# Every second numerator of a scan on VectorE in place of GpSimd, and another order of TensorE's sums

### What does this kernel compute?

```python
def _ssm_scan(u, W_x, W_dt, b_dt, A_log, D_param):
    ...
    dt = jax.nn.softplus(dt @ W_dt + b_dt)
    A = -jnp.exp(A_log)
    log_dA = jnp.einsum('bld,dn->bldn', dt, A)
    dB_u = jnp.einsum('bld,bln->bldn', dt, B_mat) * u[..., None]
    log_decay = jnp.cumsum(log_dA, axis=1)
    decay = jnp.exp(log_decay)
    h = decay * jnp.cumsum(dB_u / (decay + 1e-12), axis=1)
    y = jnp.einsum('bldn,bln->bld', h, C_mat)
    return y + u * D_param
...
y = y1 + y2 + y3 + y4      # the four directions
```

### Which lines change?

- The numerators of odd units are made by VectorE, after the first scan of the unit before and ahead of the weighing. VectorE waits there for the row of B, for `NUMT` of two units ago, and for GpSimd's first two products of the running unit. The numerators of even units stay on GpSimd.
- TensorE adds the weighed rows of the last unit after the four sums of a unit, and no more after the first.
- VectorE copies a finished block out of PSUM one unit later, since the last weighed rows are added later.

```diff
@@ GpSimd
-                        if k == 1 and u + 1 < UNITS:
+                        if k == 1 and u + 1 < UNITS and (u + 1) % 2 == 0:
                             numerator(u + 1)
@@ VectorE
+                def numerator(u):
+
+                    dve.wait_ge(b_row[u % 2], b * (UNITS * 8) + (u // 2 * 16 + 16))
+                    if u >= 2:
+                        dve.wait_ge(num_turned, b * UNITS + (u - 1))
+                    v.tensor_tensor(NUM[:, u % 2, :], DTU[:, u // NS, :], BS[u % 2], ALU.mult).then_inc(num_ready, 1)
+
                 def keep(d):
...
                         v.tensor_tensor_scan(w, a, w, 0.0, ALU.mult, ALU.add).then_inc(h_ready, 1)
+                        if k == 0 and u + 1 < UNITS and u % 2 == 0:
+                            dve.wait_ge(drive_ready, b * (UNITS * 4) + (4 * u + 2))
+                            numerator(u + 1)
                         if k == 0 and u >= 1:
                             weigh(u - 1)
-                        if k == 2 and u >= NS and u % NS == 0:
+                        if k == 2 and u > NS and u % NS == 1:
                             keep(u // NS - 1)
@@ TensorE
                         ins.then_inc(h_summed, 1)
-                        if k == 0 and u >= 1:
-                            add_rows(u - 1)
+                    if u >= 1:
+                        add_rows(u - 1)
                 add_rows(UNITS - 1)
```

### Where does the old version spend its time?

One profiled execution on the slowest core, in us unless ns is written; L12 is line 12 of the kernel. 1 busy time (PEld: TensorE's weight loads), 2 busy tenths in 40 slices (PEclk: granted clock), 3 DMA queues, 4 the chain that ended last, 5 costly groups with the idle time before them and its releaser, 6 DMA issues.

```text
span 4620.1 us, 30614 instructions
## 1 busy us (share of the span) xinstructions
PE 3638.1 (79%) x8528; PEld 1524.4 (33%) x8528; DVE 3278.9 (71%) x2096; ACT 2925.9 (63%) x2035; POOL 2819.5 (61%) x1400
## 2 busy tenths in 40 slices
PE   3888888889478888888937888888884888888888
PEld 1333333345133333334413333333441333333344
DVE  5988876176598888617659888761765988876176
ACT  4999963054499996305449999640534999964053
POOL 3999994120299999512039999941203999984120
PEclk7999998889699999989969999998996999999899
DMA  1222220000122222000012222200001222220000
GB/s 44 82 91 91 91 92 2 0 0 0 35 87 90 90 90 89 12 0 0 0 43 82 91 91 91 91 2 0 0 7 37 82 91 91 91 93 0 0 0 7
DMA packets 63255, 229.04 MB, mean 50 GB/s; under 512 B 8657, under 2 KB 9473, under 8 KB 61537
## 3 DMA queue, kind: packets, MB, share of 16 engines
q1 hardware_dynamic: 63072, 226.91, 14.6%
HBM read 223.21 MB, written 3.67 MB: 49 GB/s over the span
## 4 chain that ended last, share of the span: by engine, by line
PE 36%; POOL 35%; issue 14%; DVE 10%; ACT 3%; DMA 1%; DVEq 1%; POOLq 1%; SPq 0%; ACTq 0%
PE PS L960 35%; POOL ARENA L424 26%; POOL ARENA L407 9%; DVE PS L705 2%; DVE ARENA L744 2%; DMA STREAM<-in_x 1%; PE PS L1176 1%; DVE ST L676 1%; DVE ARENA L931 1%; DVEq L308 1%; DVE ARENA L888 0%; DVE ARENA L705 0%; DVE PS L703 0%; DVE ARENA L719 0%; DVE ARENA L692 0%
## 5 line engine op out<-in xcount | busy, mean ns | idle before, releaser
L960 PE MATMUL PS<-ARENA,IDENT 128*128 128x512 f32 x3872 | 1808.5, 608 | 621.0 <-DVE ARENA L767 342.3
L767 DVE TENSOR_TENSOR_SCAN ARENA<-PS,ARENA 128x1024 f32<-128x1024 f32 x768 | 1749.8, 2285 | 221.9 <-POOL ARENA L424 209.5
L424 POOL TENSOR_TENSOR ARENA<-ARENA 128x1024 f32<-128x1024 f32 x768 | 1800.5, 2432 | 35.2 <-ACT ARENA L558 33.6
L960 PE MATMUL PS<-ARENA 128*128 128x512 f32 (+8 forms) x3360 | 1383.4, 572 | 111.0 <-DVE ARENA L931 27.8
L960 PEld LDWEIGHTS PS<-ARENA,IDENT 128*128 128x128 f32 x3872 | 696.1, 190 | 1732.4 <-issue 680.3
L960 PEld LDWEIGHTS PS<-ARENA 128*128 128x128 f32 (+5 forms) x3360 | 600.4, 184 | 883.5 <-issue 767.7
L569 ACT ACTIVATE ARENA<-ARENA,GCOL,A 128x2048 f32<-128x2048 f32 x384 | 783.7, 2088 | 2.4
L387 POOL TENSOR_TENSOR ARENA<-ARENA 96x1024 f32<-96x1024 f32 (+1 forms) x136 | 324.4, 2385 | 449.6 <-ACT ARENA L509 439.0
L558 ACT ACTIVATE ARENA<-ARENA 128x1024 f32<-128x1024 f32 x192 | 385.7, 2009 | 0.0
L645 ACT ACTIVATE ARENA<-ARENA,A 128x4608 f32<-128x4608 f32 x48 | 197.7, 4135 | 177.7 <-PE PS L960 177.4
L550 ACT ACTIVATE PS<-STREAM,A 128x1024 f32<-128x1024 f32 x192 | 214.4, 1116 | 130.1 <-DVE ARENA L767 122.5
(11 more groups left out here) (125 smaller groups left out, 2469.1 us busy)
## 6 DMA issues: line engine op xcount, KB each, us to landing
ARENA<-bc_rows SPq DMA_DIRECT2D x288, 512.0 KB, 4.5
STREAM<-bc_rows SPq DMA_DIRECT2D x96, 512.0 KB, 3.5
STREAM<-in_x SPq DMA_DIRECT2D x8, 768.0 KB, 5.7
ARENA<-in_w SPq DMA_DIRECT2D x8, 576.0 KB, 8.5
ARENA<-in_ke SPq DMA_DIRECT2D x4, 1008.0 KB, 12.6
out_x<-STREAM SPq DMA_DIRECT2D x4, 768.0 KB, 4.3
ARENA<-in_wout SPq DMA_DIRECT2D x8, 288.0 KB, 10.1
ARENA<-in_win SPq DMA_DIRECT2D x4, 480.0 KB, 13.9
```

Of the source, the lines that this page charges most:

```text
L424: nc.gpsimd.tensor_tensor(slot, slot, by, ALU.mult).then_inc(drive_ready, 1)
L767: v.tensor_tensor_scan(w, a, w, 0.0, ALU.mult, ALU.add).then_inc(h_ready, 1)
L960: return nc.tensor.matmul(to, w, x, start=start, stop=stop)
```

### How long did it take before?

| | us |
|---|---|
| time, median of 3 runs (4623.81 to 4630.54) | 4626.84 |
| the profiled execution's own time | 4622.04 |
| its span | 4620.1 |
| TensorE matmuls, busy | 3638.1 (79%) |
| VectorE, busy | 3278.9 (71%) |
| ScalarE, busy | 2925.9 (63%) |
| GpSimd, busy | 2819.5 (61%) |
| of that, drive products (768) | 1800.5 |
| of that, numerators (192) | 467.4 |

### What did the forecast say?

GpSimd's five products bound each scan unit, about 23.2 us a pair; with one moved, VectorE's 22.5 to 22.7 us sets the pace, 0.6 us less over 96 pairs, about 57 us: 4570 us, range 4500 to 4645.

### Did it help?

Change in run time: -1.5%.

The change makes the kernel faster: 4554.5 us (4549.9 to 4558.2) beside 4625.3 us of the kernel before in the same comparison, a ratio of 0.9845 with a 95% interval of 0.9828 to 0.9862. The profiled execution has a span of 4554.4 us against 4620.1.

What follows compares the result with a forecast made beforehand.

Steps and rivals of the forecast that it cites:

- The contention: Scan stage: VectorE's new product waits about 0.9 us for the running GpSimd product, and GpSimd stands for 1.1 us.
- the prediction's case of no contention: Scan stage: a pair of units falls to 21.8 us, 96 x 1.3 us is 130 us, time near 4500 us.
- ScalarE's 21.8: Scan stage: ScalarE needs 2 x (11.6 - 0.72) = 21.8 us for a pair of units.
- VectorE's term: Scan stage, per pair: VectorE needs 20.5 us, 21.6 with the new product, 22.5 to 22.7 with the wait.
- The other term: Scan stage: a pair now takes about 23.2 us; 0.6 us less per pair, 96 times, gives about 57 us.
- The rival: Scan stage: VectorE loses the port to one more GpSimd product, pair 24.8 us, time 4780 us; chance of slower 0.22.
- The new TensorE order should be worth little by itself: Scan stage: TensorE's new order keeps the four sums early when the weighing starts 1 to 2 us later; little gain alone.

### Why was the prediction right, and which terms were off?

**The main cause.** The kernel is 71 us faster because GpSimd, whose five products filled every unit of the scan stage without a gap, lost one product of 2.3 us in every second unit. VectorE no longer waits for it: its scans waited 1.35 us in a steady unit and 221.9 us in the whole run before, and 0.1 us in the whole run after. The prediction named this bottleneck and its relief, forecast 4570 us, and the time is 4554.5. That the relief and not TensorE's order makes the gain is shown from two sides. With the order alone the kernel took 4625.8 us, its old time. With the odd numerators on VectorE and the old order it took 4580.0 us, 46 less than before, once TensorE was kept from half clock by four more matmuls in each pair of units (below).

**The contention was rightly expected, and it costs 64 to 72 us.** The prediction let the new product wait 0.9 us for the end of a running GpSimd product and GpSimd stand for 1.1. Measured: the product takes 2.26 us in the mean against 1.20 beside an idle GpSimd, a wait of 1.06 us, and four GpSimd products beside it take 10.3 us in place of 9.3. With one of its operands read from PSUM, and nothing else changed, the product took 1.20 us each time and the kernel 4482.7 us, 72 us less; 64 of these lie in the scan stages. That is the prediction's case of no contention, which it put near 4500 us: the pair fell to 21.60 us, where it had ScalarE's 21.8. (From 23.2 to 21.8 us is 1.4 us a pair, or 134 us, and not its 1.3 and 130.) The Trainium skill's page "SBUF — State Buffer" (section "Who interferes with whom") says that a VectorE instruction with two SBUF inputs contends with a GpSimd instruction that reads SBUF, and one with at most one SBUF input, outside the modes that use two ports, does not. The traces agree on both, with 2.26 and 1.20 us.

**VectorE's term was mis-sized.** The prediction took VectorE's need for a pair of units from the steady units before (20.5 us, 21.6 with the new product, 22.5 to 22.7 with the wait). But the scans in those units were fed at GpSimd's pace: three took 6.93 us. Left alone, four take 8.8 us, 2.19 from start to start, and VectorE's own work in a pair is 19.8 us; the numerator adds 2.35, from its start to that of the weighing behind it. So the steady pair fell to 22.2 us, further than forecast. The other term was too large: the steady 23.2 us a pair were charged for all 24 pairs of a stage, while the first units of a stage before ran faster on products that GpSimd had made ahead. After the change GpSimd gets less far ahead there (in the first image it stands 9.94 us until VectorE's first numerator), and the first three pairs of the first image take 65.1 us against 64.5 before. From a stage's first unit to its last (119.6 to 669.1 us) the mean pair before is 22.9 us, after it is 22.1 (119.7 to 650.2). The gain is 96 x 0.8, where the prediction had 96 x 0.6. The two errors pull opposite ways, some 40 us and some 24, so it is in part luck that 4570 lies only 16 us from the measured time.

**The rival did not come.** VectorE was to lose its turn at SBUF to a second GpSimd product, since the next one stands ready, and the pair to grow to 24.8 us. The longest of the 96 numerators took 3.34 us, which has room for one GpSimd product ahead of it and not for two; the median is 2.43. Though GpSimd's next product stood ready, VectorE came first at the end of the running one, all 92 times that there was one.

**"The new TensorE order should be worth little by itself" is true and misses the point.** By itself it is worth nothing, but with the old order the relief of GpSimd turns into a loss. The prediction gave the reason for the new order rightly (it keeps the four sums early when the weighing starts late) and put no price on it. With the odd numerators on VectorE and the old order the kernel took 4746.4 us, 121 us more than before the change. The numerator delays the weighing, the weighing holds the sums back, and TensorE, idle for 3.71 us, is granted 0.57 of its clock in the next 4 us. Under the old order five pieces of work (four sums and an addition of weighed rows) must then end ahead of the next weighing; they take 10.55 us in place of 8.85, and VectorE waits 1.97 us in each pair. With four matmuls by zeros in that gap and the order still the old one the clock stayed at 1.00, the wait fell to 0.30 us and the time to 4580.0 us. The new order does not always save the clock (after the change 30 of 53 idle times of 1.97 us are followed by 3.4 us at the lower level), but it takes one of the five pieces off the way from one weighing to the next, and that weighing then waits only 0.26 us. There the half clock is nearly free: a steady pair with it takes 22.45 us and the next one 21.88, together what two pairs at full clock take (22.15 each). The page "TensorE: Matmul & The Clock Gate" of the Trainium skill (section "HAM oscillation — how this bites in real kernels") tells of a kernel in which waits of some 3 to 5 us between bursts of matmuls let each next burst start at the lower clock. The 0.57 after 3.71 us of idle time agrees; the half clock after 1.97 us is what these traces show beyond it.

**What sets the pace now.** VectorE has next to no idle time left in a steady pair (none at full clock, 0.26 us where TensorE falls to half clock), and about 1.06 us of the pair is its numerator's wait for GpSimd. With that wait away, ScalarE is next: the pair stood at 21.60 us then, and VectorE waited 0.58 us for a decay.

### What carries over to other kernels?

When work is moved off the bottleneck, cost the engine that takes it by what it needs when nothing feeds it slowly, and look at which operands the moved work reads: two from SBUF beside a busy GpSimd cost twice the time here, and with one from PSUM the product took its undisturbed time. Follow the delay further to TensorE as well: 3.71 us of idle time ahead of a burst of matmuls was followed by half its clock here, and the number of matmuls between two waits then decided what that cost. Test a change of two parts part by part: here one alone is worth nothing and the other alone is a loss of 121 us.

### What was not expected of the hardware?

TensorE's clock fell to the lower level around 79 of the 80 idle times of more than 3 us in the scan stages of the kernel with the old order. Idle times of 1.39 us in the two kernels with the old order, of 1.46 us in the kernel before, and of 1.6 to 1.7 us in the kernel after and in the one with the new order alone (182 of them) were all followed by records at full clock. Between them the kernel after shows both: of its 53 idle times of 1.97 us in the steady parts of the scan stages 30 were followed by 3.4 us at the lower level and 23 were not. One of the first kind and one of the second, TensorE's timeline and the granted clock of the stretches behind it:

```profile
611.61 10.98 PE L970 MATMUL PS<-ARENA,IDENT 128*128 128x512 f32 x21 [1.97 <-DVE ARENA L752]
434.33 1.98 PE L970 MATMUL PS<-ARENA,IDENT 128*128 128x512 f32 x4 [1.97 <-DVE ARENA L752]
```

```profile
611.00:615.00 4.00, 3.39 (x4) 1.41 (x5) 4.00 (x3) 3.97 (x4) 4.00 (x3) 0.59 0.71 207
615.00:619.00 4.00, 4.00 (x11) 1.77 (x10) 4.00 (x3) 3.46 (x3) 4.00 (x2) 0.98 0.14 57
434.00:438.00 4.00, 3.45 (x8) 1.35 (x8) 4.00 (x3) 3.97 (x3) 4.00 (x3) 1.00 0.76 233
```

So the length of the idle time alone does not tell which level follows; what decides at 1.97 us is not shown by these runs. And more work made a kernel faster: in the kernel with the old order, eight records of matmuls by zeros in each pair of units took 166 us off.
